# Time mixing of a four-stage kernel: quotient by a sigmoid weight, exponents on ScalarE, one root, keys and values read in PSUM

## What was changed

The quotient (e_prev * num + e_cur * v) / (e_prev * den + e_cur) is rewritten as average + w * (v - average), where average = num / den and w is the sigmoid of (k + bonus - top - log den). VectorE forms only this one difference; ScalarE makes both scan exponents from it by a clipped affine (Relu with a bias of the bound decay + bonus), followed by the exponential. The first den is 1 instead of 0. Keys and values are no longer copied to SBUF; VectorE reads them in PSUM. The two layer norms that follow one another at the start take one root instead of two. The orders of TensorE, ScalarE and VectorE are rewritten around this. Eleven instead of fifteen weight groups are transposed in time mixing, all of them behind the output projection, with 30 instead of 50 filler transposes; thirteen instead of nine stand in expert choice, eight instead of seven of them before the picks, and its filler transposes stay 21 and 64.

The removed bodies of the VectorE functions stand in the kernel above.

```diff
-        self.turned_early = (range(0, 7), range(7, 11), range(11, 15))
-        self.turned_late = range(15, len(self.all_tiles()))
+        self.turned_early = range(0, 11)
+        self.turned_late = range(11, len(self.all_tiles()))
...
-        k = sb("k", [P, C, B, T])
-        v = sb("v", [P, C, B, T])
+        swing = sb("swing", [P, C, B, T])
+        logs = sb("logs", [P, C, B, T])
+        average = sb("average", [P, C, B, T])
...
-        STAY_WARM = 50
+        STAY_WARM = 30
+        KEPT_BETWEEN_ROOTS = 3
...
-                nc.gpsimd.memset(den[:, :, :, 0:1], 0.0).then_inc(made, 1)
+                nc.gpsimd.memset(den[:, :, :, 0:1], 1.0).then_inc(made, 1)
...
+                def project_keys(b):
+                    pe.wait_ge(w_kept, 1)
+                    pe.wait_ge(xs_ready, C * (b + 1))
+                    for c in range(C):
+                        pe.wait_ge(mix_ready, C * b + c + 1)
+                        for o in range(C):
+                            last = nc.tensor.matmul(ps[:, 4 + 2 * b + o, :], w_t[:, KEY, c, o * P:(o + 1) * P],
+                                                    mixed[:, c, b, :], start=c == 0, stop=c == C - 1)
+                            if c == C - 1:
+                                last.then_inc(proj, 1)
+
+                def project(i, b):
+                    if i == VALUE:
+                        pe.wait_ge(w_kept, 2 if b == 0 else 4)
+                    else:
+                        pe.wait_ge(d_ready, C * (b + 1))
+                    bank = (0 if i == VALUE else 4) + 2 * b
+                    for o in range(C):
+                        cols = slice(o * P, (o + 1) * P)
+                        for c in range(C):
+                            nc.tensor.matmul(ps[:, bank + o, :], w_t[:, i, c, cols], xs[:, c, b, 1:], start=c == 0,
+                                             stop=False)
+                            last = nc.tensor.matmul(ps[:, bank + o, :], w_prev[:, i - 1, c, cols], xs[:, c, b, :T],
+                                                    start=False, stop=c == C - 1)
+                        last.then_inc(proj, 1)
+
                 turn_rows(0)
                 turn_weight(KEY)
+                turn_weight(VALUE)
+                pe.wait_ge(sem("pool_made"), 10)
+                project_keys(0)
                 turn_rows(1)
-                turn_weight(VALUE)
                 turn_weight(GATE)
+                project_keys(1)
                 turn_weight(OUT)
-                pe.wait_ge(sem("pool_made"), 9)
...
-                for i in (KEY, VALUE, GATE):
+                for i in (VALUE, GATE):
                     for b in range(B):
                         project(i, b)
 
                 def add_rows(b):
+                    pe.wait_ge(v_read, b + 1)
+                    pe.wait_ge(xn_ready, TB * (b + 1))
                     for t in tiles_of[b][::2]:
...
-                pe.wait_ge(v_kept, C * B)
-                pe.wait_ge(xn_ready, NT)
-                add_rows(0)
+                for b in range(B):
+                    add_rows(b)
+                    project_out(b)
                 pe.wait_ge(r_kept, C * B)
                 pe.wait_ge(core.f_in, core.f_in_total)
-                core.turn_groups(pe, core.turned_early[0], core.turn_banks)
-                project_out(0)
-                core.turn_groups(pe, core.turned_early[1], core.turn_banks)
-                add_rows(1)
-                project_out(1)
-                core.turn_groups(pe, core.turned_early[2], core.turn_banks)
-                idle = core.turned_early[2][0]
+                core.turn_groups(pe, core.turned_early, core.turn_banks)
+                idle = core.turned_early[-len(core.turn_banks)]
                 pe.wait_ge(sem("ffn_w_replaced"), idle + 1)
...
+                def root_both(b):
+                    act.wait_ge(var_half, b + 1)
+                    a(std_both[:, half_of[b]], norm.mv[:, half_of[b], 1], ACT.Sqrt, scale=1.0 + LN_EPS,
+                      bias=eps_squared[:]).then_inc(std_half, 1)
...
+                def scan_weights(b):
+                    act.wait_ge(w_turned, 3 + b)
+                    for c in range(C):
+                        act.wait_ge(d_ready, C * b + c + 1)
+                        a(ed[:, c, b], diff[:, c, b], ACT.Relu, scale=-1.0, bias=bound[:, c:c + 1]).then_inc(clipped, 1)
+                        a(ec[:, c, b], diff[:, c, b], ACT.Relu, bias=minus_bound[:, c:c + 1]).then_inc(clipped, 1)
+                    act.wait_ge(clipped, 2 * C * (b + 1))
+                    a(ed[:, :, b], ed[:, :, b], ACT.Exp, scale=-1.0).then_inc(scan_exp, 1)
+                    a(ec[:, :, b], ec[:, :, b], ACT.Exp, scale=-1.0).then_inc(scan_exp, 1)
 
...
                 def invert(b):
                     act.wait_ge(den_ready, b + 1)
-                    a(ed[:, :, b], ed[:, :, b], ACT.Ln).then_inc(den_inverse, 1)
+                    a(logs[:, :, b], den[:, :, b, :T], ACT.Ln).then_inc(den_inverse, 1)
                     act.wait_ge(den_inverse, 2 * b + 1)
-                    a(ed[:, :, b], ed[:, :, b], ACT.Exp, scale=-1.0).then_inc(den_inverse, 1)
-
-                invert(0)
-                for b in range(B):
+                    a(average[:, :, b], logs[:, :, b], ACT.Exp, scale=-1.0).then_inc(den_inverse, 1)
+
+                def normal_rows(b):
+                    for t in tiles_of[b]:
+                        a(xn[:, t, :], x[:, t, :], ACT.Identity, scale=norm.inv[:, t:t + 1], bias=shift[:, t:t + 1]) \
+                            .then_inc(xn_ready, 1)
+
+                def gates(b):
+                    act.wait_ge(lowered, b + 1)
+                    a(diff[:, :, b], diff[:, :, b], ACT.Sigmoid).then_inc(weight_ready, 1)
                     for o in range(C):
                         act.wait_ge(proj, C * (B * GATE + b) + o + 1)
                         a(r[:, o, b, :], ps[:, 4 + 2 * b + o, :], ACT.Sigmoid).then_inc(r_kept, 1)
-                core.keep_groups(act, core.turned_early[0], core.turn_banks)
+
+                root_both(0)
+                act.wait_ge(vec_turned, 1)
+                nc.scalar.copy(vec[:].rearrange("p i c -> p (i c)"), ps[:, OUT, 0:7 * C]).then_inc(vec_kept, 1)
+                act.wait_ge(vec_kept, 1)
+                a(rest[:], vec[:, MIX_K:MIX_R + 1], ACT.Identity, scale=-1.0, bias=core.ones[:, 0:1]) \
+                    .then_inc(rest_ready, 1)
+                for c in range(C):
+                    keep_row(0, c)
+                root_both(1)
+                a(norm.std[:], norm.mv[:, :, 1], ACT.Sqrt, bias=core.ln_eps[:]).then_inc(std_and_decay, 1)
+                keep_weight(KEY)
+                a(decay[:], vec[:, DECAY, :], ACT.Exp).then_inc(std_and_decay, 1)
+                keep_weight(VALUE)
+                for c in range(C):
+                    keep_row(1, c)
+                    act.wait_ge(xs_ready, C + c + 1)
+                    a(swing[:, c, 1], xs[:, c, 1, 1:], ACT.Copy, scale=vec[:, MIX_K, c:c + 1]).then_inc(part_ready, 1)
+                keep_weight(GATE)
+                act.wait_ge(shift_and_bounds, 2)
+                scan_weights(0)
+                keep_weight(OUT)
+                scan_weights(1)
+                invert(0)
+                act.wait_ge(shift_and_bounds, 1)
+                normal_rows(0)
                 invert(1)
-                core.keep_groups(act, core.turned_early[1], core.turn_banks)
-                root(5, 0)
-                core.keep_groups(act, core.turned_early[2][:1], core.turn_banks)
-                root(6, 1)
+                gates(0)
+                normal_rows(1)
+                gates(1)
+                root(3, 0)
+                core.keep_groups(act, core.turned_early[:KEPT_BETWEEN_ROOTS], core.turn_banks)
+                root(4, 1)
                 act.wait_ge(tail_inverse, 1)
                 for t in tiles_of[1]:
                     norm.affine(out_rows, xl, t).then_inc(tail_normed, 1)
-                core.keep_groups(act, core.turned_early[2][1:], core.turn_banks)
+                core.keep_groups(act, core.turned_early[KEPT_BETWEEN_ROOTS:], core.turn_banks)
 
...
-                def inverse(dst, n, b):
-                    dve.wait_ge(std_half, n)
-                    link(V.reciprocal(dst[:, half_of[b]], norm.std[:, half_of[b]]))
-
-                def second_variance(b):
+                def normalize_both(b):
                     own = half_of[b]
-                    variance = norm.mv[:, own, 1]
-                    link(V.tensor_tensor(variance, variance, norm.inv[:, own], ALU.mult))
-                    V.tensor_tensor(variance, variance, norm.inv[:, own], ALU.mult).then_inc(var_half, 1)
-
-                def both_norms(b):
-                    own = half_of[b]
-                    link(V.tensor_tensor(inv_both[:, own], inv_both[:, own], norm.inv[:, own], ALU.mult))
+                    dve.wait_ge(std_half, b + 1)
+                    link(V.reciprocal(inv_both[:, own], std_both[:, own]))
```

(187 more changed lines are left out.)

38 lines of the change are left out of this document (15 added, 23 removed).

## What the kernel has to compute

```python
# L0_attn: B, T, H = 2, 512, 256
x = _layer_norm(hidden_state, ln_w, ln_b)
sx = concatenate([zeros, x[:, :-1, :]], axis=1)
xk = sx + mix_k * (x - sx)          # xv and xr in the same way
r = sigmoid(xr @ Wr.T); k = xk @ Wk.T; v = xv @ Wv.T
def step(carry, kv):                # scan over T
    num, den, norm = carry
    kt, vt = kv
    ct = curr_w + kt
    cn = maximum(ct, norm)
    e_prev, e_cur = exp(norm - cn), exp(ct - cn)
    out = (e_prev * num + e_cur * vt) / (e_prev * den + e_cur)
    dpn = decay + norm              # decay = -exp(time_decay)
    new_norm = maximum(dpn, kt)
    e_d, e_k = exp(dpn - new_norm), exp(kt - new_norm)
    return (e_d * num + e_k * vt, e_d * den + e_k, new_norm), out
out = residual + (r * wkv) @ Wo.T
# then L0_ffn (expert choice, 16 experts), L1_attn (delta rule), L1_ffn (expert mixture),
# each between layer norms and added to the running rows
```

## Where the time went without the edit

| what | us |
|---|---|
| three timed runs | 446.47, 453.93, 445.57 |
| span of the profiled execution | 438.3 |
| TensorE matmul busy | 380.7 (87%) |
| VectorE busy | 293.5 (67%) |
| ScalarE busy | 263.3 (60%) |
| first running maximum of keys on VectorE begins | 22.4 |
| last gating product ends | 65.3 |
| ScalarE begins the root of expert choice | 77.9 |
| ScalarE begins the root of delta attention | 114.7 |

### Profiler output for the unedited kernel

The page is one execution under the profiler, slowest core; times in us unless marked ns, Lnnn a source line. Parts: engine busy times, 40 slices in busy tenths (PEclk is TensorE's granted clock), DMA queues, the critical chain, the costliest instruction groups (busy, mean ns, idle before and its releaser), DMA issues. The chain is left out here.

```text
span 438.3 us, 10922 instructions
## 1 busy us (share of the span) xinstructions
PE 380.7 (87%) x4358; PEld 302.5 (69%) x4358; DVE 293.5 (67%) x717; ACT 263.3 (60%) x545; POOL 99.2 (23%) x154
## 2 busy tenths in 40 slices
PE   1999989889779977999977998987999799888993
PEld 0644478878767766898655655676888588777892
DVE  5799999687624657877853577787897455442555
ACT  1879894677446778953553367567855335553533
POOL 6295002500000002200027300030077300001760
PEclk9999999998999999999999999998899989999997
DMA  7799200000000000000000000000012450222322
GB/s 221 217 362 293 90 0 1 1 1 1 0 2 1 3 3 2 3 1 0 1 0 4 5 4 4 1 4 0 0 37 102 159 173 1 97 97 96 99 84 96
DMA packets 18956, 24.87 MB, mean 57 GB/s; under 512 B 2582, under 2 KB 17068, under 8 KB 18860
## 3 DMA queue, kind: packets, MB, share of 16 engines
q1 hardware_dynamic: 17372, 19.99, 14.0%
q0 software_dynamic: 1536, 4.20, 3.0%
HBM read 18.02 MB, written 9.18 MB: 62 GB/s over the span
## 5 line engine op out<-in xcount | busy, mean ns | idle before, releaser
L1601 PE MATMUL ps<-third,ident 128*128 128x160 f32 (+39 forms) x186 | 36.8, 347 | 1.4 <-DVE area L2002 1.1
L1601 PEld LDWEIGHTS ps<-third,ident 128*128 128x128 f32 x186 | 28.6, 190 | 8.8 <-DVE third L1982 4.7
L2579 POOL DMA_INDIRECT stored<-results_dram,slots x16 | 17.5, 1091 | 63.4 <-DMA results_dram<-stored 58.8
L1812 ACT ACTIVATE area<-ps,own_side 128x512 f32<-128x512 f32 (+2 forms) x18 | 16.0, 1018 | 20.9 <-PE ps L1580 20.9
L1982 DVE TENSOR_TENSOR third<-area 128x124 f32<-128x124 f32 (+15 forms) x31 | 27.7, 895 | 1.0
L2390 PE MATMUL ps<-routed_up,xm_r 128*128 x138 | 23.1, 304 | 5.1 <-DVE stored L2681 2.7
L2332 PE MATMUL ps<-xm_r,gate_r 128*128 128x512 f32 x96 | 26.4, 412 | 1.1 <-ACT stored L2497 0.7
L1870 ACT COPY area<-third 32x128 f32<-32x128 f32 x64 | 18.9, 295 | 12.7 <-DVE third L2043 11.5
L2348 PE MATMUL ps<-down_r,hidden_r 128*128 128x256 f32 x192 | 25.8, 287 | 0.2
L2348 PEld LDWEIGHTS ps<-down_r,hidden_r 128*128 128x128 f32 x192 | 24.8, 193 | 1.6 <-DVE hidden_r L2669 0.6
L2574 POOL DMA_INDIRECT rows_dram<-xm,slots x16 | 19.6, 1224 | 25.6 <-DVE owner L2648 21.0
(11 more groups left out here) (399 smaller groups left out, 1002.9 us busy)
## 6 DMA issues: line engine op xcount, KB each, us to landing
stored<-in_L_ffn_sw_dram SPq DMA_DIRECT2D x3, 1024.0 KB
stored<-in_L_ffn_w_dram SPq DMA_DIRECT2D x1, 2048.0 KB
results_dram<-stored SPq DMA_DIRECT2D x2, 1024.0 KB, 5.4
stored<-rows_dram SPq DMA_DIRECT2D x1, 1920.0 KB, 10.7
x<-L_attn_hidden_state_dram SPq DMA_DIRECT2D x4, 256.0 KB, 3.5
out_dram<-x SPq DMA_DIRECT2D x4, 256.0 KB, 2.2
rows_dram<-L_attn_hidden_state_dram SPq DMA_DIRECT2D x1, 896.0 KB
stored<-rows_dram SPq DMA_DIRECT2D x1, 768.0 KB, 5.6
```

The costliest lines, as they stand in the source:

```text
L1601: last = nc.tensor.matmul(summed_rows(run, start, run[1], j + 1), ident[:], new_terms(j, start, run[1]), start=False, stop=True, skip_grou ...
L1812: last = a(spread_rows(r, count, side), rows, ACT.Copy, scale=core.own_side[:, side:side + 1])
L2579: nc.gpsimd.indirect_dma_start(found[:, k, t, :], None, core.results_dram, bass.IndirectOffsetOnAxis(slots[:, k, t:t + 1], 0)) \
```

## On the chip

Change in run time: +0.95%.

The changed kernel takes 447.68 us (median of 20 runs, 445.34 to 451.84), the kernel before 445.25 us in the same series (20 runs). The ratio is 1.0095, with a 95% interval of 1.0074 to 1.0116: about 4 us slower. The ratio leaves out slow runs, those over 1.5% above the fastest of their kernel, so it is not the ratio of these two medians, which lie 2.4 us apart.

The account below looks back on a forecast made before the run. VectorE was taken to bound time mixing; 10 us gained there, 3 lost at its end and 7 given back in expert choice summed near zero, leaning slightly faster: 445.0 us, range 438 to 449.5 us.

Parts of the forecast that it names:

- this mechanism: Expert choice: five groups instead of two follow the picks, the third waits for ScalarE until 110.0 us, 64 transposes (8.8 us) behind.
- its sum: Whole kernel: -10 + 3 + 7 us, near zero, leaned slightly below to 445.0 us.
- The VectorE part: Time mixing on VectorE: the last gating product ends at about 55 us, 10 us earlier.
- The terms as given: Time mixing: first maximum at 15.6 instead of 22.4 us, about 5 us less per batch, 1.6 mixing and 2 waiting added.
- The step that failed: End of time mixing: PE's late groups and warming transposes end the stage at about 71 instead of 77.9 us, gain 7.
- the term put at 3: PE's tail in time mixing: eight groups behind ScalarE's last affine pass, half a microsecond each, then 3.4 us of warming transposes.
- The loss in expert choice: Expert choice: the next stage, released by PE at 114.7, starts some 6.5 to 7.5 us later in its own time.
- waits in the tail might overlap: Long tail: its waits may partly overlap, the reason to lean slightly below a sum near zero.

## Afterwards

### Why the prediction was wrong

The main cause of the measured outcome is shown: expert choice, whose arithmetic was not touched, took 44.7 instead of 36.9 us, because four more weight groups were moved into it. Five groups then stand behind the picks instead of two, the third waits for a bank that ScalarE frees only after its output pass, and the 64 filler transposes behind them run from 110.4 to 117.8 us, while VectorE is done at 111.1. With the groups moved alone, in the kernel before, expert choice took 44.7 us as well and the kernel 11 us more than before (ratio 1.0255). With the groups put back in the changed kernel it took 36.2 us and the kernel was level with before (442.5 against 444.3 us). With 16 instead of 64 fillers behind the moved groups it took 39.7 us, and the kernel was level with before too (441.8 us). Time mixing gained only 4.6 us against this loss of 7.9. The prediction named this mechanism and read it off the right rows, but its sum came out on the wrong side: 445.0 us and a touch faster, against a ratio of 1.0095.

- The VectorE part came out near: the forecast let the last gating product end 10 us earlier, at 55, and it ended 11.0 us earlier, at 54.25 us. Some of that is luck. The terms as given (a start 6.8 us earlier, 5 us less for each of two batches, 3.6 us of mixing and waits back) add up to 52 us, not 55. Measured, the start came 7.5 us earlier; a batch keeps six of the seven passes behind its scans, not five, so that fewer and shorter rows gave 8.7 us and not 10; and mixing and waits took 5.2 us back, the waits 3.7 of them where 2 were expected.
- The step that failed is the next one: that only 3 of these 10 us are lost before time mixing closes, all of them in the row of groups and fillers at its end. Of the 11.0 us, 6.5 were lost, and the function ended at 73.3 instead of 71 us. The trace divides them. About 2.5 us went in the output projection, for which the sum had no term: the second batch's operand was ready at 54.25 us, but TensorE first finished the first batch and added the second batch's rows, and began its projection at 56.86; before, it began at 65.33 on an operand ready at 65.28. VectorE so finished only 8.6 us earlier. The other 4.0 us are TensorE's own tail, the term put at 3. The estimate took the groups at their old pace, but TensorE waited 2.6 us for a bank, which ScalarE freed only behind its last affine pass, and then turned sixteen tiles in 3.38 instead of 1.91 us, at the lower clock level for most of them (0.83 in this stretch, against 1.00 before). The fillers behind came late and took 3.7 us instead of 3.4; without them the function ended at 70.4 us, 3.0 us earlier, and expert choice took the same 44.7 us.
- The loss in expert choice was taken at 6.5 to 7.5 us and measured 7.9. From the end of ScalarE's output pass to the close of the block 10.9 us passed instead of 4.6, which is 6.3, and that is the mechanism forecast. The other 1.6 us come ahead of the picks: the clock was 0.66 in the stretch from 80 to 90 us, before 0.83, so the matrix products that the picks wait for took longer. With the groups put back these 1.6 us were gone. Their size is not firm, since the same part differed by 1.1 us between two profiles of the kernel before.
- The two moved functions together are 3.3 us later (118.1 against 114.7 us), where the sum had them level. The 1.5 us by which the prediction leaned to the faster side, on the thought that waits in the tail might overlap, had no row behind it.
- It counted nothing behind expert choice. The last function took 139.9 and 139.8 us in two profiles of the kernel before, and 142.3 to 143.7 us in every changed one; delta attention varied both ways (181.9 to 187.2 us). The traces show more time at the lower clock in the last function (a granted clock of 0.92 to 0.94 over it, before 0.95) and, in the full change, 1.0 us more of waiting for the routed rows. Whether the change brings this about stays open: both profiles of the kernel before are of executions 4 to 5 us faster than its median.

The Trainium skill ("TensorE: Matmul & The Clock Gate", "What's actually happening" in the part on the clock gate) says that the clock is released by activity and falls back in idle time, and that how many matmuls run at the lower clock varies from run to run of the same kernel. The trace agrees with the first part behind the waits: behind TensorE's 2.6 us wait in time mixing sixteen tiles took 3.38 us, and behind the 4.83 us wait in expert choice twelve took 2.90. From 80 to 87 us it does not agree: there the clock fell with TensorE busy throughout. The second part shows in the two profiles of the kernel before: from 80 to 90 us the clock was 0.83 in one and 1.00 in the other.

The Trainium skill (the same page, "Why this matters for your kernels") advises against idle gaps of TensorE between bursts of matmuls, and filler transposes serve that aim. The runs here say only where they did not pay: 30 of them at the end of time mixing held the block 3.0 us, and 48 of 64 at the end of expert choice 5.0 us, and neither was missed in the function after it.

### What to carry to other kernels

When work is moved between functions that all engines leave together, ask in each what ends last, and what queues behind the moved work: here a row of fillers that had run beside the other engines and outlasted VectorE by 0.45 us came to outlast it by 6.7 us. A transpose into one of few banks also inherits the place of the copy that frees the bank, so count how many of them fit before the next long pass of the copying engine. A gain on the bounding engine has to be followed to the end of its block: of 11.0 us on VectorE, 8.6 reached VectorE's end and 4.6 the block's.

### What the hardware showed that was not expected

- VectorE and GpSimd slow each other when VectorE reads both operands in SBUF, and did not where one of them lay in PSUM. The first fence is the kernel before, the second the changed one; two scans each:

```profile
29.14 2.73 DVE L679 TENSOR_TENSOR_SCAN top<-decay,k 128x512 f32<-128x512 f32 x2
...
40.06 2.34 DVE L700 TENSOR_TENSOR_SCAN num<-w_nat,diff 128x512 f32<-128x512 f32 x2
```

```profile
21.41 2.33 DVE L661 TENSOR_TENSOR_SCAN top<-decay,ps 128x512 f32<-128x512 f32 x2 [0.33 <-PE ps L461]
```

  In the kernel before GpSimd worked from 18.9 to 38.9 us, and the scans over SBUF took 2.58 to 2.73 us in that time and 2.34 us after it. In the changed kernel it worked from 18.0 to 30.5 us; the scan over keys in PSUM took 2.33 us at 21.41, beside it, as at 14.87, without it, and the next scan over SBUF, at 25.16, took 2.63 (the one at 30.12, with GpSimd at work only at its start, still took 2.52). GpSimd paid more: three of its products (L216) took 3.0 to 3.3 us beside VectorE's SBUF rows in the kernel before, and 1.41 us beside the scan over PSUM at 21.55. So the keys in PSUM are not read faster in themselves; what they spare is this meeting of two engines.
- Switching ScalarE's function table costs a row of 1.28 us and nothing more that the trace shows: the next activation starts 1.30 us after the load begins (45.03 and 46.33 us in the kernel before).
